# The experts' second bias: from a TensorE record in the sum to a VectorE addition from a table

**Trace summary.** One profiled execution on the slowest core, in us unless ns is written; L12 is line 12 of the kernel. 1 busy time (PEld: TensorE's weight loads), 2 busy tenths in 40 slices (PEclk: granted clock), 3 DMA queues, 4 the chain that ended last, 5 costly groups with the idle time before them and its releaser, 6 DMA issues. The chain is left out here.

```text
span 1633.4 us, 29225 instructions
## 1 busy us (share of the span) xinstructions
PE 1415.6 (87%) x8822; PEld 1119.8 (69%) x8823; DVE 893.1 (55%) x2156; ACT 822.8 (50%) x1707; POOL 895.1 (55%) x737
## 2 busy tenths in 40 slices
PE   4699969999999639999999996367998899999992
PEld 3478869999999514454545544246787899999991
DVE  6864513333333226999999999358543233333330
ACT  4333436666666315555465453152343566666660
POOL 3377725555555425787777776125773355555552
PEclk9899979999999858988899998668999999999996
DMA  8365635555555341001111000324564455555555
GB/s 295 108 214 180 228 93 91 90 92 90 91 91 93 48 138 52 13 14 52 65 65 53 26 14 26 102 79 162 181 221 146 96 92 91 89 89 92 85 83 113
DMA packets 140475, 165.15 MB, mean 101 GB/s; under 512 B 20227, under 2 KB 124995, under 8 KB 139811
## 3 DMA queue, kind: packets, MB, share of 16 engines
q0 software_dynamic: 42192, 61.14, 21.4%
q1 hardware_dynamic: 89750, 94.57, 19.1%
q10 hardware_dynamic: 8448, 8.39, 1.5%
HBM read 88.38 MB, written 84.80 MB: 106 GB/s over the span
## 5 line engine op out<-in xcount | busy, mean ns | idle before, releaser
L936 PE MATMUL m_eph<-m_exT,m_ew1s 128*128 128x128 f32 x3520 | 432.0, 276 | 0.0
L936 PEld LDWEIGHTS m_eph<-m_exT,m_ew1s 128*128 128x128 f32 x3520 | 413.5, 193 | 0.4 <-issue 0.3
L898 DVE SCALAR_TENSOR_TENSOR m_eaT<-m_eph,m_ew1s,m_ege 128x128 f32<-128x128 f32 x440 | 134.2, 347 | 410.5 <-ACT m_ege L864 410.5
L830 POOL DMA_INDIRECT sum_scratch<-m_ey,m_esidx x110 | 170.9, 1553 | 177.2 <-DVE m_esidx L889 173.6
L864 ACT ACTIVATE m_ege<-m_eph,m_ew1s 128x128 f32<-128x128 f32 x440 | 137.4, 363 | 218.7 <-PE m_eph L936 218.6
L849 ACT ACTIVATE m_ew1s<-m_w 128x1028 f32 x220 | 233.0, 1059 | 25.2 <-issue 15.2
L362 POOL DMA_INDIRECT xg_scratch<-m_xg,m_pos x192 | 198.1, 1032 | 78.3 <-issue 58.2
L947 PE MATMUL m_epy<-m_w,m_eaT 128*128 x880 | 226.6, 380 | 0.0
L722 PE MATMUL m_ph<-m_xTs,m_ws1s 128*128 128x512 f32 x768 | 185.6, 400 | 10.9 <-DVE m_aT L547 10.9
L1182 POOL TENSOR_TENSOR t_P<-t_S,t_rT 128x512 f32<-128x512 f32 x128 | 162.1, 1274 | 56.3 <-DVE t_S L1286 42.4
L722 PEld LDWEIGHTS m_ph<-m_xTs,m_ws1s 128*128 128x128 f32 x768 | 146.6, 193 | 44.9 <-DVE m_aT L547 8.1
(11 more groups left out here) (194 smaller groups left out, 1991.7 us busy)
## 6 DMA issues: line engine op xcount, KB each, us to landing
m_exg<-xg_scratch SPq DMA_DIRECT2D x220, 136.0 KB, 2.2
m_w<-in_fc_wT SPq DMA_DIRECT2D x30, 512.0 KB, 5.2
t_part<-sum_scratch SPq DMA_DIRECT2D x16, 512.0 KB, 5.8
m_w<-in_fc_wT SPq DMA_DIRECT2D x30, 256.0 KB, 6.5
m_xg<-in_x SPq DMA_DIRECT2D x8, 512.0 KB, 7.4
sum_scratch<-m_xr ACTq DMA_DIRECT2D x8, 512.0 KB, 5.2
x_scratch<-t_x SPq DMA_DIRECT2D x8, 512.0 KB, 2.9
t_xr<-x_scratch SPq DMA_DIRECT2D x8, 512.0 KB, 3.9
```

What stands on the lines that cost most here:

```text
L830: pool.indirect_dma_start(out=sums[b % 2][:, :], out_offset=bass.IndirectOffsetOnAxis(ap=sidx[b % R][:, 0:1], axis=0), in_=y[b % R][:, :], ...
L898: last = dve.scalar_tensor_tensor(aT[q % 2][:, f, :], ph[q % 2][:, f, :], w1s[q % R][:, b1 + f:b1 + f + 1], ge[q % 2][:, f, :], ALU.add, A ...
L936: last = pe.matmul(ph[q % 2][:, f, :], w1s[q % R][:, k * 2 * F + f * P:k * 2 * F + (f + 1) * P], xT[q % 2][:, k, :], start=k == 0, stop=k ...
```

**Starting point.**

| what | before |
|---|---|
| median of three runs | 1630.32 us (1628.63 to 1634.74) |
| the profiled execution: its own time | 1635.08 us |
| its span | 1633.4 us |
| TensorE (PE) busy | 1415.6 us, 87% |
| VectorE (DVE) busy | 893.1 us, 55% |
| ScalarE (ACT) busy | 822.8 us, 50% |
| GpSimd (POOL) busy | 895.1 us, 55% |
| fc1 records, L936, 3520 | 432.0 us, 276 ns each |
| fc2 records, L947, 880 | 226.6 us, 380 ns each (mean of the group) |
| fc2 bias records, L945, 220 | 273 ns each (median) |
| scale, L907, 220 | 104.6 us, 475 ns each |
| first expert stage, PE records | from about 225 us to about 558 us |
| second expert stage, PE records | from about 1270 us to about 1602 us |

**Computes.**

```python
h = jnp.einsum('td,efd->etf', xt, fc1_w) + fc1_b[:, None, :]
xh, g = (h[..., :F], h[..., F:])
a = jax.nn.gelu(g, approximate=False) * xh * geglu_mult[:, None, :]
yexp = jnp.einsum('etf,edf->etd', a, fc2_w) + fc2_b[:, None, :]
y = jnp.einsum('etd,te->td', yexp, comb)
```

**Patch.** The bias scratch and the bias tile shrink from 16 rows of 256 to the shared expert's one. Each expert stage gets a table of the 15 experts' biases in float32 (3840 elements a partition), the same on all 128 partitions. It is loaded by one DMA which SyncE issues between the loads of the rows of block 0 and block 1. fc2 loses its bias record. VectorE adds the table's row to the product out of PSUM into one of two new tiles, and scales from there. For this VectorE now looks up the expert of each block in registers as well. fc2 waits for VectorE's addition two blocks back, where it waited for its scaling.

```diff
--- before.py
+++ after.py
@@ -43,8 +43,6 @@
 RW = D + 1 + E
 GE = 32
 W1 = KD * 2 * F + 2 * KF
-NBIAS = E * D + D
-B2, BS2 = 0, E * D
 MIX_R, MIX_W, MIX_K, MIX_V, MIX_G = range(5)
 
 
@@ -114,7 +112,7 @@
         xg_dram = dram("xg_scratch", ((NB + E) * P, RW), FP32)
         x1_dram = dram("x1_scratch", (T, D), FP32)
         x2_dram = dram("x2_scratch", (T + P, D), FP32)
-        bias_dram = dram("bias_scratch", (3, NBIAS), BF16)
+        bias_dram = dram("bias_scratch", (3, D), BF16)
 
 
         sums_dram = [dram(f"sum{q}_scratch", (T + P, D), FP32) for q in range(2)]
@@ -131,7 +129,7 @@
 
 
         gate = sb("gate", [P, KD, GE])
-        bias = sb("bias", [P, NBIAS], BF16)
+        bias = sb("bias", [P, D], BF16)
         zero = sb("zero", [P, RW])
 
 
@@ -242,8 +240,8 @@
                 pos = small("pos", [P, TOPK, NT], I32)
                 ppos = small("ppos", [P, E], I32)
                 if first:
-                    braw = w2[0:E + 1, raw:raw + D]
-                    bpart = w2[0:E + 1, raw + D:raw + D + 3 * D // 2].bitcast(BF16).rearrange("e (n d) -> e n d", n=3)
+                    braw = w2[0:1, raw:raw + D]
+                    bpart = w2[0:1, raw + D:raw + D + 3 * D // 2].bitcast(BF16).rearrange("e (n d) -> e n d", n=3)
 
                 x_v = x_src[0:T, :].rearrange("(i p) d -> p i d", p=P)
                 sum_v = sums[0][0:T, :].rearrange("(i p) d -> p i d", p=P)
@@ -266,8 +264,7 @@
                     if first:
                         sp.wait_ge(s_gate, 1)
                         sp.dma_start(gate[:, :, 0:E], gate_wT.rearrange("(k p) e -> p k e", p=P)).then_inc(s_gate, 16)
-                        sp.dma_start(braw[0:E, :], fc2_b[:, :]).then_inc(s_braw, 16)
-                        sp.dma_start(braw[E:E + 1, :], s_fc2_b.rearrange("(o d) -> o d", o=1)).then_inc(s_braw, 16)
+                        sp.dma_start(braw[:, :], s_fc2_b.rearrange("(o d) -> o d", o=1)).then_inc(s_braw, 16)
                     load(2)
                     load(3)
                     sp.dma_start(ws1[:, :, :], s_fc1_wT.rearrange("(k p) f -> p k f", p=P)).then_inc(s_ws, 16)
@@ -283,7 +280,7 @@
                                      bcast(zero[:, :], 1, NB - NF)).then_inc(s_tail, 16)
                         sp.wait_ge(s_bpart, 3)
                         for n in range(3):
-                            sp.dma_start(bias_dram[n].rearrange("(e d) -> e d", d=D), bpart[:, n, :]).then_inc(s_bout, 16)
+                            sp.dma_start(bias_dram[n:n + 1, :], bpart[:, n, :]).then_inc(s_bout, 16)
                         sp.wait_ge(s_bout, 3 * 16)
                         for n, r in enumerate((0, 32, 64)):
                             sp.dma_start(bias[r:r + 1, :], bias_dram[n:n + 1, :]).then_inc(s_bin, 16)
@@ -422,7 +419,7 @@
                         dve.tensor_tensor(many[:, cs, :], rank[:, cs, :], hot[:, 2, cs, :], ALU.add).then_inc(s_hot, 1)
 
                     def split_bias():
-                        dve.wait_ge(s_braw, 2 * 16)
+                        dve.wait_ge(s_braw, 16)
                         for n in range(3):
                             if n:
                                 ch.link(dve.tensor_tensor(braw[:, :], braw[:, :], bpart[:, n - 1, :], ALU.subtract))
@@ -740,7 +737,7 @@
                         pe.wait_ge(s_alo, (c + 1) * KFS)
                         after(pe, s_acc, c)
                         for t in range(TC):
-                            pe.matmul(py[:, t, :], ones3[:, :], bias[:, BS2:NBIAS], start=True, stop=False)
+                            pe.matmul(py[:, t, :], ones3[:, :], bias[:, :], start=True, stop=False)
                             last = products(py[:, t, :], lambda i, f: aTs[:, i, f, t * P:(t + 1) * P],
                                             lambda j, f: ws2s[:, j, f, :], KFS, start=False)
                         last.then_inc(s_y, 1)
@@ -776,13 +773,15 @@
                 return sem(f"{tag}e_{n}")
             s_in = [s(f"in{q}") for q in range(R)]
             s_add = [s(f"add{q}") for q in range(2)]
-            s_tr, s_xT, s_w1, s_h, s_ge, s_a, s_y, s_ysb, s_meta, s_share, s_total = (
-                s(n) for n in ("tr", "xT", "w1", "h", "ge", "a", "y", "ysb", "meta", "share", "total"))
+            s_tr, s_xT, s_w1, s_h, s_ge, s_a, s_y, s_ysb, s_meta, s_share, s_total, s_b2, s_yb = (
+                s(n) for n in ("tr", "xT", "w1", "h", "ge", "a", "y", "ysb", "meta", "share", "total", "b2", "yb"))
             with ExitStack() as sc:
                 xg = [sb(f"{tag}_exg{q}", [P, RW], scope=sc) for q in range(R)]
                 sidx = [sb(f"{tag}_esidx{q}", [P, 1], I32, scope=sc) for q in range(R)]
                 share = [sb(f"{tag}_eshare{q}", [P, 1], scope=sc) for q in range(R)]
                 y = [sb(f"{tag}_ey{q}", [P, D], scope=sc) for q in range(R)]
+                b2 = sb(f"{tag}_eb2", [P, E * D], scope=sc)
+                yb = [sb(f"{tag}_eyb{q}", [P, D], scope=sc) for q in range(2)]
                 w1s = [sb(f"{tag}_ew1s{q}", [P, W1], scope=sc) for q in range(R)]
                 xT = [sb(f"{tag}_exT{p}", [P, KD, P], scope=sc) for p in range(2)]
                 ge = [sb(f"{tag}_ege{p}", [P, KF, P], scope=sc) for p in range(2)]
@@ -819,6 +818,8 @@
                         after(sp, s_meta, b - R + 1)
                         after(sp, s_share, b - R + 1)
                         sp.dma_start(xg[b % R][:, :], xg_dram[b * P:(b + 1) * P, :]).then_inc(s_in[b % R], 16)
+                        if b == 0:
+                            sp.dma_start(b2[:, :], bcast(fc2_b.rearrange("e d -> (e d)"), 0, P)).then_inc(s_b2, 16)
 
                 @block.gpsimd
                 def _(pool):
@@ -900,21 +901,30 @@
                                                             ALU.add, ALU.mult)
                         last.then_inc(s_a, 1)
 
-                    def scale(h, q):
+                    def scale(h, q, e):
                         b = U * h + q
+                        if isinstance(h, int) and b == 0:
+                            dve.wait_ge(s_b2, 16)
                         dve.wait_ge(s_y, b + 1)
                         dve.wait_ge(s_share, b + 1)
-                        dve.tensor_scalar(y[q % R][:, :], py[q % 2][:, :], share[q % R][:, 0:1], None,
+                        dve.tensor_tensor(yb[q % 2][:, :], py[q % 2][:, :], b2[:, bass.ds(e * D, D)],
+                                          ALU.add).then_inc(s_yb, 1)
+                        dve.wait_ge(s_yb, b + 1)
+                        dve.tensor_scalar(y[q % R][:, :], yb[q % 2][:, :], share[q % R][:, 0:1], None,
                                           ALU.mult).then_inc(s_ysb, 1)
 
                     def turn(h, first, last):
+                        words = [word_of(dve, h, 0)]
                         for q in range(U):
                             meta(h, q)
                             product(h, q)
+                            if q in (1, 6):
+                                words.append(word_of(dve, h, len(words)))
                             if not first or q >= 1:
-                                scale(*at(h, q, -1))
+                                scale(*at(h, q, -1), expert(dve, words, q - 1))
+                        if last:
+                            scale(h, U - 1, expert(dve, words, U - 1))
                     turns(dve, turn)
-                    scale(NQ - 1, U - 1)
 
                 @block.tensor
                 def _(pe):
@@ -941,12 +951,11 @@
                     def fc2(h, q, e):
                         b = U * h + q
                         pe.wait_ge(s_a, b + 1)
-                        after(pe, s_ysb, b - 1)
-                        pe.matmul(py[q % 2][:, :], ones3[:, :], bias[:, bass.ds(e * D + B2, D)], start=True, stop=False)
+                        after(pe, s_yb, b - 1)
                         for k in range(KF):
                             last = pe.matmul(py[q % 2][:, :], aT[q % 2][:, k, :],
                                              w2[:, bass.ds(e * (KF * D) + k * D, D)],
-                                             start=False, stop=k == KF - 1)
+                                             start=k == 0, stop=k == KF - 1)
                         last.then_inc(s_y, 1)
 
                     def turn(h, first, last):
```

**After the run.** Faster: a run takes 0.77% less time than it did.

| what | before | after |
|---|---|---|
| median of seven runs each | 1634.74 us (1628.63 to 1641.41) | 1621.63 us (1618.96 to 1624.37) |
| ratio, 95% interval | | 0.9923 (0.9898 to 0.9948) |
| span of the profiled execution | 1633.4 us | 1621.4 us |
| PE busy | 1415.6 us | 1395.0 us |
| VectorE busy | 893.1 us | 967.0 us |

What follows compares the result with a forecast made beforehand. The prediction took TensorE to bound the expert stages. From 1630.3 us it took off 24 for the bias records and added 12 for the table's load and 1 for the stage ends: 1619 us, range 1608 to 1628 us.

Steps and rivals of the forecast that it cites:

- a record costs the distance between starts: Expert stages' fc2: removing the bias record saves 0.11 us a block, not 0.27, so 24 us over 220 blocks.
- VectorE has room: Expert stages' blocks: with an addition of about 0.47 us, VectorE is busy roughly 1.8 of 2.87 us, still under TensorE.
- The end of each stage: Last block of each expert stage: VectorE's addition delays its scatter by about 0.5 us, so 1 us over both stages.
- The load is paid at the start of each stage: Stage starts: TensorE idles for nearly the whole 1.97 MB table transfer, 6 us with its start, 12 us for both.
- The slow way: Stage starts: the table loads at 124 GB/s, taking 16 us, 32 us for both stages; time about 1639 us.

**Why the prediction was right.**

The forecast was 1619 us from 1630.3, 11 us less; measured were 13 us between the medians (8.5 to 16.7), and 11.2 us by the stages' own lengths in the traces. The kernel before had a median of 1630.3 us in the three runs that the forecast started from, of 1634.7 in the seven beside the changed kernel, and of 1631.2 in the thirteen beside the experiments. So a part of the 13 us is the spread of these medians, and the 11.2 is the better figure. The main cause of the outcome is two terms that stand against each other. TensorE sets the rate of the expert stages, and a block without the bias record takes 2.87 instead of 2.98 us, 23.6 us over both stages. Then 11.4 us of this are lost at the starts of the stages: there the table's load stands ahead of block 1's rows in SyncE's queue, and TensorE transposes these rows before it starts any fc1. The last 1.0 us is lost behind the last blocks. With the record alone taken out, the kernel was 20.4 us faster (ratio 0.987); with the load alone put in, it was 12.0 us slower (1.0062); and with the whole change but the load four places later in the queue, behind block 4's rows, it was 22.8 us faster (0.985). By the lengths of the stages in the traces these three are -23.2, +11.3 and -22.8 us.

- **TensorE bounds the stages, and a record costs the distance between starts.** The prediction took 0.11 us a record, not the 0.27 us of its duration, so 24 us. The stages' own lengths gave 23.6. Taking the 0.27 at face value would have promised 60 us.
- **VectorE has room.** The prediction put its work at roughly 1.8 of 2.87 us a block, with an addition of 0.47. It was less: the addition took 0.41, the scaling fell from 0.48 mostly to 0.35, and VectorE was busy for 1.47 us a block (51.4 of 100 us, at 2.87 us a block). TensorE shows no gap in the middle of a stage. With the table filled with zeros and not loaded, the changed kernel was 23.4 us faster than the one before, and its stages ran from the first to the last fc2 product in the same 311.5 us as with the record alone taken out. So this work costs nothing there.
- **The end of each stage.** 0.5 us a stage was predicted; the traces give 0.47 and 0.52.
- **The load is paid at the start of each stage.** Predicted were 5.6 us a stage for the bytes at 350 GB/s, and 6 us with the time to start the transfer. Block 1's transposes came 5.35 and 5.16 us later, as if 1.97 MB had moved at 367 and 381 GB/s. From issue to landing the table's own load took 7.8 and 7.1 us. The whole start grew by 5.85 and 5.57 us. That 11.4 us came so near to the 12 is in part luck: the delay of the rows was 10.5 us, less than the prediction charged, and 0.9 us came from a cause that it did not name (below).
- **The slow way did not happen.** The way to 1639 us had the table at the rate of the row loads, 124 GB/s, so 16 us a stage. The same source row read 128 times held up the rows no longer than the large loads' rate in the kernel's first 60 us, about 350 GB/s, would have.

That the load's place in the queue costs and not its bytes was the prediction's reason for charging the whole transfer. It is shown by the kernel that moves the load behind block 4's rows: same bytes, and the standstill before block 1's transposes is gone (0.16 us idle instead of 5.80). The Trainium skill, page "DMA: Bandwidth & Descriptors", section "Queues, rings and completion order", says that each DMA engine takes the descriptors of one ring in order, though a later transfer may still finish first. The trace agrees with the first half: the rows' load, issued 0.48 us behind the table's, reached TensorE 5.35 us later than without the table, counted from block 0's rows. No run here shows a later transfer finishing first.

What the prediction did not have is TensorE's clock. Of the 11.4 us at the starts, 10.5 are rows that came later. The other 0.9 came after they had landed. In the kernel before, fc1 of stage 2's first block took 3.28 us and the second 1.95; in the changed kernel they took 3.62 and 2.09, and in stage 1 the second took 2.48. The mean granted clock from 224 to 240 us was 0.57, against 0.80 before. The windows of the changed kernel over this stretch, over the first fc1 of stage 1, and over a later stretch show the two levels (the third figure from the end is the clock):

```profile
224.00:240.00 16.00, 8.49 (x45) 7.94 (x46) 1.26 (x6) 6.09 (x14) 0.00 (x0) 0.57 0.52 184
...
232.70:235.80 3.10, 3.10 (x16) 3.10 (x16) 0.00 (x0) 0.38 (x1) 0.00 (x0) 0.50 0.01 3
...
242.00:250.00 8.00, 8.00 (x64) 7.57 (x63) 4.26 (x15) 5.72 (x15) 4.80 (x3) 1.00 0.56 90
```

0.50 is 1.2 GHz, with 3.62 us for an fc1, and 1.00 is 2.4 GHz, with 1.95 us. After the longer standstill TensorE did somewhat more of its work at the lower level. The kernel with the load alone shows it again: the second fc1 of its stages took 2.72 and 2.26 us, while in the kernels without the load or with the load moved it took 1.95 to 2.23.

**What to carry to other kernels.**

When a record is taken out of a saturated TensorE stream, price it by the distance between starts, and check that the engine which takes over the work has idle time in that same stage. Then look at what the replacement has to load, and at which small transfer the load is queued in front of: here the engine that needed that transfer stood still for nearly the whole of the large one. A table whose first reader comes late belongs behind the loads whose readers come early; here that place alone decided between 11.2 and 22.8 us, by the stages' lengths in the traces.

**What the runs showed of the hardware.**

The scaling became cheaper as it moved its source. Out of PSUM it took 476 ns (473 to 485); out of SBUF it mostly takes 353, but up to 681. All the long ones meet a scatter on GpSimd, but not every one that meets a scatter is long. Of the 220 scalings of the changed kernel, the 165 that run beside no scatter all take 0.35 us. Of the 55 that overlap one, 23 take 0.35 us as well; four that begin 0.48 to 0.60 us into a scatter take 0.56 to 0.68 and end about 1.16 us into it, and 28 that begin 1.21 to 1.27 us into one take 0.39 to 0.43 and end about 1.64 us from its start. These are three scalings, two from the middle of stage 1 and one from the end of stage 2, with the scatters beside them in the changed kernel's timeline:

```profile
400.22 1.55 POOL L831 DMA_INDIRECT sum_scratch<-m_ey,m_esidx  x1 [1.89 <-DVE m_esidx L890]
...
401.44 0.43 DVE L913 TENSOR_SCALAR m_ey<-m_eyb,m_eshare 128x256 f32<-128x256 f32 x1
...
402.60 1.55 POOL L831 DMA_INDIRECT sum_scratch<-m_ey,m_esidx  x1 [0.82 <-DVE m_esidx L890]
...
404.31 0.35 DVE L913 TENSOR_SCALAR m_ey<-m_eyb,m_eshare 128x256 f32<-128x256 f32 x1
...
1589.77 1.56 POOL L831 DMA_INDIRECT out_x<-m_ey,m_esidx  x1 [0.96 <-issue]
1589.79 0.42 DVE L910 TENSOR_TENSOR m_eyb<-m_epy,m_eb 128x256 f32<-128x256 f32 x1 [0.86 <-PE m_epy L956]
1590.25 0.68 DVE L913 TENSOR_SCALAR m_ey<-m_eyb,m_eshare 128x256 f32<-128x256 f32 x1
```

The scaling at 404.31 runs while GpSimd is idle and takes 0.35 us. The one at 401.44 begins 1.22 us into a scatter and takes 0.43. The one at 1590.25 begins 0.48 us into a scatter and takes 0.68, while the addition just before it, inside the same scatter, takes its usual 0.42. The Trainium skill, page "SBUF — State Buffer", section "Who interferes with whom", says that VectorE and GpSimd share a port pair under a lock, that a `tensor_scalar` may enter a mode which needs it, and that an instruction with at most one SBUF input outside these modes does not. The trace agrees with both, the scaling by 0.35 against 0.68 us, the addition (one input in PSUM, one in SBUF) by 410 to 426 ns over all its 220 records. No run here isolates the lock, and which part of a scatter holds the scaling up is read only from where the long ones end. It cost this kernel no time in the middle of a stage, since VectorE has idle time there.
